# Moving normalisation tiles to ScalarE and low halves to VectorE in the preparation of a cross attention

### What does this kernel compute?

```python
def _L0_xattn_ref(x, latents, ln_m_g, ln_m_b, ln_l_g, ln_l_b, Wq, Wkv, Wout):
    x = layer_norm(x, ln_m_g, ln_m_b)              # context: 4096 rows of 256
    lat = layer_norm(latents, ln_l_g, ln_l_b)      # latents: 256 rows of 256
    q = lat @ Wq
    kv = jnp.concatenate([x, lat], axis=1) @ Wkv
    k, v = jnp.split(kv, 2, axis=-1)
    ...                                            # 16 heads of 64, softmax, out @ Wout
```

### What does the change do?

ScalarE normalises tiles 1, 2 and 3 of every context group (before: tile 3, and tile 2 in even groups), VectorE tile 0 and the two latent tiles. GpSimd takes the two low halves of group 1 alone and VectorE all sixteen others (before: thirteen and five). ScalarE's first use of the exponential, which loads its table, moves from behind the last copy out to behind the third root. VectorE's third chain moves ahead of the low half of the first weights and of group 2's halves.

```diff
         def by_act(g, j):
 
-            return g > 0 and (j == 3 or j == 2 and g % 2 == 0)
+            return g > 0 and j >= 1
...
-        DVE_LO = [(g, DC - 1) for g in range(GROUPS) if g % 2 == 0]
-        POOL_LO = [(g, c) for g in range(GROUPS) for c in range(DC) if (g, c) not in DVE_LO]
+        POOL_LO = [(1, c) for c in range(DC)]
+        DVE_LO = [(g, c) for g in range(GROUPS) for c in range(DC) if (g, c) not in POOL_LO]
...
                 root(CHAIN0 + 2 * LN_STEPS + 3, slice(*CHAINS[2]))
+                nc.scalar.activation(spare[:, 3:4], gbs[:, 0, 0:1], ACT.Exp)
                 for g in range(3, GROUPS):
                     turn_step(g)
                     if g + 2 < GROUPS:
                         norm_step(g + 2)
-
-                nc.scalar.activation(spare[:, 3:4], gbs[:, 0, 0:1], ACT.Exp)
...
                 for n in range(3 * QUARTER, NTC):
                     stats_step(n)
+                chain(2, nothing)
                 dve.wait_ge(w_hi, 1)
                 nc.vector.scalar_tensor_tensor(W_lo[:, 0], W_raw[:, :, :, :], W_UP, W_hi[:, 0], ALU.mult,
                                                ALU.subtract).then_inc(w_lo, 1)
                 high_step(2)
-                chain(2, nothing)
```

### What does the profiler show before the change?

The page is one execution under the profiler, slowest core; times in us unless marked ns, Lnnn a source line. Parts: engine busy times, 40 slices in busy tenths (PEclk is TensorE's granted clock), DMA queues, the critical chain, the costliest instruction groups (busy, mean ns, idle before and its releaser), DMA issues. The chain is left out here.

```text
span 650.4 us, 15498 instructions; the slowest of 8 cores (645.1 to 650.4 us)
## 1 busy us (share of the span) xinstructions
PE 559.7 (86%) x6266; PEld 419.1 (64%) x6266; DVE 479.8 (74%) x590; ACT 387.0 (60%) x735; POOL 236.4 (36%) x264
## 2 busy tenths in 40 slices
PE   0438689999999999999999999999999995885787
PEld 0424369758965885697589569857965884562454
DVE  7998548777877787687768777877877774465885
ACT  0455267566656756675666567566755664374774
POOL 5146350164036105602630461065026202242694
PEclk9858979999999999999999999999999999555899
DMA  8916660162035005402520440153025102950000
GB/s 201 237 6 190 189 157 4 40 144 63 26 70 135 18 28 118 102 2 64 126 57 26 99 115 11 34 134 78 2 62 127 34 3 61 294 178 2 1 1 10
DMA packets 48488, 52.83 MB, mean 81 GB/s; under 512 B 7584, under 2 KB 35616, under 8 KB 47904
## 3 DMA queue, kind: packets, MB, share of 16 engines
q1 hardware_dynamic: 48416, 51.83, 32.1%
HBM read 23.36 MB, written 0.13 MB: 36 GB/s over the span
## 5 line engine op out<-in xcount | busy, mean ns | idle before, releaser
L654 DVE TENSOR_TENSOR PL<-PR 128x1024 f16<-128x1024 f32 x136 | 166.4, 1228 | 51.6 <-ACT PR L490 51.2
L647 DVE TENSOR_REDUCE maxes<-psS 128x4 f32<-128x2048 f32 (+1 forms) x72 | 156.5, 2173 | 63.1 <-PE psS L791 63.1
L490 ACT ACTIVATE PR<-psS 128x1024 f32<-128x1024 f32 x136 | 139.7, 1027 | 56.6 <-PE psS L802 56.5
L372 POOL TENSOR_TENSOR K_lo<-Kf,K_hi 128x512 f16<-128x512 f32 x56 | 64.6, 1154 | 246.4 <-ACT Kf L456 244.5
L379 POOL TENSOR_TENSOR VP<-Vf,VP 128x256 f16<-128x256 f32 x136 | 92.4, 679 | 53.1 <-ACT VP L483 40.1
L813 PE MATMUL psK<-VP,PR 128*128 128x129 f16 x1088 | 84.6, 220 | 0.2 <-ACT PR L490 0.2
L711 PE MATMUL psV<-Wqkv_hi,XT_hi 128*128 128x128 f16 x544 | 75.7, 221 | 8.6 <-ACT VP L483 7.9
L802 PE MATMUL psS<-QA,KS 128*128 128x256 f16 x544 | 81.9, 273 | 0.9
L802 PE MATMUL psS<-QB,KU 65*128 65x256 f16 x544 | 80.6, 272 | 0.0
L813 PEld LDWEIGHTS psK<-VP,PR 128*128 128x128 bf16 x1088 | 71.4, 98 | 6.4 <-ACT PR L490 1.9
L711 PE MATMUL psV<-Wqkv_hi,XT_lo 128*128 128x128 f16 x544 | 75.5, 221 | 0.0
(11 more groups left out here) (250 smaller groups left out, 861.5 us busy)
## 6 DMA issues: line engine op xcount, KB each, us to landing
W_late<-in_experts SPq DMA_DIRECT2D x11, 768.0 KB, 12.9
KS<-K_hi SPq DMA_DIRECT2D x64, 128.0 KB, 2.3
KS<-K_lo SPq DMA_DIRECT2D x64, 128.0 KB, 2.4
KU<-K_hi SPq DMA_DIRECT2D x64, 128.0 KB, 2.4
W_early<-in_experts SPq DMA_DIRECT2D x6, 768.0 KB, 12.8
W_early<-in_ctx SPq DMA_DIRECT2D x4, 1024.0 KB, 11.1
Wqkv_raw<-in_L_xattn_Wkv SPq DMA_DIRECT2D x16, 128.0 KB, 2.6
Wqkv_raw<-in_L_xattn_Wq SPq DMA_DIRECT2D x8, 128.0 KB, 2.3
```

The source lines that it names most:

```text
L372: nc.gpsimd.tensor_tensor(K_lo[:, slot, cols], Kf[:, u % 2, 0:unit_width(u)], K_hi[:, slot, cols], ALU.subtract).then_inc(k_lo2, 1)
L490: nc.scalar.activation(PR[:, buf, :], psS[:, buf, :], ACT.Exp, scale=S_SCALE).then_inc(probs, 1)
L647: nc.vector.tensor_reduce(out, scores_, AX.X, ALU.max).then_inc(guess_read, 1)
L654: nc.vector.tensor_tensor(PL[:, buf, :], PR[:, buf, :], hi, ALU.subtract).then_inc(rest, 1)
```

### How long did it take before?

| | before |
|---|---|
| median of 3 runs | 652.01 us |
| profiled execution: time, span | 652.14 us, 650.4 us |
| busy in the span: PE, DVE, ACT, POOL | 559.7, 479.8, 387.0, 236.4 us |
| busy from 40 to 52 us: PE, DVE, ACT, POOL | 8.39, 11.93, 8.92, 7.41 us |
| ScalarE's square root of the third chain begins | 37.66 us |
| granted TensorE clock, 26 to 40 us, 40 to 52 us, 52 to 60 us | 0.56, 0.50, 0.82 |
| first guess of scores begins (L791) | 57.59 us |

### What was expected?

VectorE was taken to pace the preparation, with ScalarE slower after the change. The first guess, near 55.0 instead of 57.59 us, gives 652.0 - 2.6 = 649.4 us, range 647.3 to 651.4.

### Faster or slower?

The edit saved 0.66% of the run time.

The changed kernel takes 647.57 us (median of 4 runs, 646.47 to 648.48) against 652.01 us: ratio 0.9934, interval 0.9914 to 0.9955, or 4.4 us faster. The forecast was 649.4 us. Times here are medians of fast runs: in two of the eleven runs of the kernel whose experts' loads go out later, and in one of the five whose loads stand behind the key copies, some cores of one die were granted a lower clock and the time was over 667 us, and these three are left out.

The account below looks back on a forecast made before the run.

Parts of the forecast that it names:

- VectorE set the pace: Preparation: VectorE is the pacing engine, busy for 11.93 of the 12 us between 40 and 52 us.
- much of its time was waiting beside GpSimd: VectorE's preparation: three normalisations alone took 0.35 us each; two beside a GpSimd low half of 2.44 us took 2.41 us.
- both parts count: VectorE's preparation: losing twelve normalisations and, from group 2, GpSimd's interference, against eleven added low halves, gives 2.35 us a round.
- ScalarE becomes the slower engine: Preparation rounds: ScalarE's two turns of 0.72 and three normalisations of 0.54 make 3.1 us, against VectorE's 2.35 us.
- the rounds would not get faster: Preparation: rounds stay at about 3.1 us but start earlier; the last normalisation ends 2.0 us earlier, near 47.5 us.
- taking the table load out of ScalarE's path to the first keys brings time: End of preparation: the table load of 1.28 us leaves ScalarE's path to the first keys, helping the first guess start earlier.
- the first guess is what the preparation hands on: Before the eight pairs: first guess starts near 55.0 instead of 57.59 us; most of the 2.6 us should reach the end.
- The other side: Preparation: ScalarE waits of half a microsecond or more per group plus late second root's stall; 653.5 us, slower chance 0.07.
- the second chain: Preparation: it ends 0.8 us later, because its root waits behind ScalarE's extra tiles.

### Why was the prediction right in its direction and range, and wrong in what carries the gain?

**The main cause.** The change makes the preparation's last turn of tiles end 3.5 us earlier (the experts' loads, which wait for it, go out at 48.00 instead of 51.52 us). Behind those loads in the DMA queue stand the copies of the first pair's keys, and ScalarE waits about 11 us for them, until 78.30 instead of 81.86 us. These copies free the key buffers that ScalarE needs for the seventh block of keys. So the earlier loads bring the end of the first pair forward by 3.4 us (second pair's Q_lo at 120.33 instead of 123.72 us). The time fell by 4.4 us, 652.01 to 647.57, with an interval of 0.9914 to 0.9955 (2.9 to 5.6 us) that holds the 3.4. That the loads' start carries this was shown by moving it alone: loads 2.9 us later, kernel 2.4 us slower; loads behind the key copies, kernel 9.3 us faster. The remaining 1 us lies behind the second pair's start in the two profiled executions, and is not explained. Some 0.7 us of it goes with the normalisations: from the second pair's Q_lo to the end the median of the eight cores is 526.8 us before and 526.1 us after, 526.1 us with only the normalisations moved and 527.1 us with only the low halves moved.

**Right: VectorE set the pace, and much of its time was waiting beside GpSimd.** The forecast read both from the trace of before. It took a GpSimd row of 2.44 us for one low half; the row holds two, 1.22 us each, and the two normalisations beside them took 1.2 us each. With the low halves moved alone, two normalisations fell from 2.41 to 0.73 us, a low half on VectorE from 1.53 to 0.65 us, and the kernel took 649.86 us. With GpSimd given unread subtractions in the changed kernel, a normalisation went from 0.41 back to 1.24 us and the kernel took 650.44 us. The Trainium skill, "SBUF — State Buffer", section "Who interferes with whom", says that VectorE's casts and `tensor_scalar` can enter two-port modes, in which VectorE and GpSimd shut each other out for a whole instruction, and that a VectorE instruction with two SBUF inputs contends with a GpSimd instruction that reads SBUF. The trace agrees: casts, normalisations and two-input subtractions grew, a normalisation to about the length of one GpSimd subtraction, while eight `bn_stats` of one input took 2.70 us in both kernels, beside GpSimd for their first 1.1 us in the changed one and with none beside them before.

**Right: both parts count.** Moving only the normalisations gave 649.71 us. By the start of the experts' loads the low halves alone bring 51.52 - 49.61 = 1.91 us and the normalisations alone 1.63 us, together 3.54 us against the 3.52 us of the whole change. The third chain's new place was not run by itself. The table load's costs 0.52 us; if the four parts add up, the chain's is worth about as much, but this is not shown.

**Right: ScalarE becomes the slower engine, but its round was mis-sized.** The forecast added two copies out of 0.72 us and three normalisations of 0.54 us to 3.1 us, and said the rounds would not get faster. The rows that it named show means of 769 and 593 ns; its figures are the timeline's groups of two, 1.43 and 1.08 us, halved. In the changed kernel the five overlap at their ends, 1.43 + 1.58 = 3.01 us by their durations, and the round measures 2.80 us. Four rounds are 11.3 us, not 12.3. The first begins at 34.61 us, behind a root at 32.97 us and 1.64 us for root and table load; the forecast had 33.4 and 1.5. Its terms add up to 33.4 + 1.5 + 12.3 = 47.2 us, though it wrote 47.5. The last normalisation ended at 45.92 us, 3.5 us earlier than before, where 2.0 was forecast. If these 1.6 us reach the end as the loads' start does, they are most of the 1.8 us by which 649.4 us was too high; the measured time lies only 0.3 us inside the range's lower end of 647.3 us.

**Wrong: that taking the table load out of ScalarE's path to the first keys brings time.** With it put back behind the last copy the kernel took 647.72 us, the same within its interval, and the experts' loads went out 0.52 us earlier. Before the change ScalarE waited 0.75 us for TensorE right after that load and the queries' high half: the load had filled a gap. In its new place it stands in ScalarE's full queue.

**Wrong: that the first guess is what the preparation hands on.** The first guess is TensorE's first product of keys and queries; it started at 53.31 instead of 57.59 us, where 55.0 was forecast. The forecast took the guess's gain as the kernel's, "most of it should reach the end". With the experts' loads 2.90 us later and the first guess unmoved (53.33 us) the kernel took 649.95 us, 2.4 us more. With GpSimd's unread work the first guess came 8.9 us later and the loads 4.8 us, and the kernel was only 2.9 us slower. With the loads issued behind the first pair's key copies it took 638.2 us, 9.3 us less: the 11 us of waiting were on the path. That the size came out near is luck: the loads' gain of 3.5 us and the guess's 4.3 us lie near each other, and both above the forecast's 2.6.

**The other side did not come.** The forecast had named 653.5 us for it. It needed half a microsecond more per group in ScalarE's waits between turns and normalisations; those rounds had none. The second root did come late, and VectorE stood 1.30 us before it, but the second chain still ended only 0.3 us later than before (26.09 against 25.79 us), where 0.8 us had been forecast.

### What carries over to other kernels?

A fast subtraction on GpSimd is not free for VectorE: compare the same VectorE instruction with and without GpSimd beside it (here 0.35 against 1.2 us), and move work back to the fuller engine if it costs less there than the waits it ends. Before you credit a stage with an earlier start of the next, look which wait ends last in that next stage, on the DMA queue too: here it was a copy behind a prefetch of 4.5 MB, first read at 543 us. A prefetch that shares a queue with small copies on the path is better placed behind them: here that gave 9.3 us.

### What did the hardware show that was not expected?

- A DMA queue holds small copies back for long. The six loads of 768 KB took 12.89 us to issue, the two small loads and the next pair's weights 8 us more, and the first key copy went out 24.7 us after the first load; the buffer came back 30.3 us after it. The Trainium skill, "DMA: Bandwidth & Descriptors", section "Queues, rings and completion order", has it that on each DMA engine descriptors are consumed in ring order. No run here shows the order inside the rings. What the trace shows is that the key copies were issued late: once issued, they landed in about 2.3 us (median).
- TensorE's clock follows the wait. In this view by windows (the clock stands ahead of the DMA share) the changed kernel, in ScalarE's long wait, and the kernel with GpSimd's unread work, whose wait was only 4.85 us:

```profile
75.00:85.00 10.00, 5.01 (x36) 3.60 (x37) 2.29 (x1) 4.22 (x11) 4.26 (x5) 0.53 0.90 204
85.00:100.00 15.00, 14.49 (x196) 12.10 (x195) 9.51 (x10) 10.33 (x22) 5.65 (x8) 0.97 0.32 75
```

```profile
75.00:85.00 10.00, 7.73 (x75) 4.30 (x73) 6.08 (x3) 4.55 (x12) 4.51 (x6) 1.00 0.70 160
85.00:100.00 15.00, 14.16 (x192) 11.59 (x191) 10.58 (x10) 10.63 (x25) 8.31 (x12) 1.00 0.55 125
```

  The granted clock of 0.53 is near the lower level (1.2 GHz), 1.00 the upper (2.4 GHz); before the fall TensorE had stood idle in that wait since about 71.3 us, and it began again at 80.0 us. In the other kernel it stood idle for 1.9 us only. The kernel that came 8.9 us late to the first guess kept the upper clock here, and at the second pair's Q_lo it was only 1.6 us behind (121.89 against 120.33 us).
